# Another pipeline for the dense groups beside the attention: first-layer products at distance 2, projection at 3, squares to scaling at 4, a third buffer of transposed rows

## What was changed

The products of the first layer move from distance 1 to 2, the projection from 2 to 3, squares (2), inverse (2) and scaling (3) all to 4, the store from 3 to 5. The transposed rows get three buffers in place of two, and `copy_x` waits for the projection two groups back. The squares are written to the group's output buffer, in place of a buffer of their own, so they wait for the store of two groups back. The order within a step and the places of the attention's duties change with it.

```diff
@@ -1253,8 +1253,9 @@
 
         self.X, self.XT, self.MA, self.MB, self.OUT = (pair(w) for w in "X XT MA MB OUT".split())
         self.Y = pair("Y") if add_in_sbuf else None
+        self.XTs = self.XT if add_in_sbuf else [*self.XT, kit.sb(f"{name}_XT2", [T, C], F32, ctx)]
         self.t_bank, self.a_bank, self.b_bank, self.o_bank = (bank[:, 0:C] for bank in banks)
-        self.norm = Spread(kit, ctx, f"{name}_sp", n)
+        self.norm = Spread(kit, ctx, f"{name}_sp", n) if add_in_sbuf else None
         self.x_in, self.stored = ([kit.sem(f"{name}_{w}{b}") for b in range(2)] for w in ("x_in", "stored"))
         self.turned, self.xt, self.a_mul, self.a, self.b_mul, self.b, self.out_mul, self.y, self.x4 = (
             kit.sem(f"{name}_{w}") for w in "turned xt a_mul a b_mul b out_mul y x4".split())
@@ -1413,25 +1414,37 @@
             pe.wait_ge(self.b, g + 1)
             for j in range(G):
                 at = slice(j * T, (j + 1) * T)
-                self.nc.tensor.matmul(o[:, at], self.XT[b][:, at], k.ident[:, :], start=False, stop=False)
+                self.nc.tensor.matmul(o[:, at], self.XTs[g % 3][:, at], k.ident[:, :], start=False, stop=False)
                 self.nc.tensor.matmul(o[:, at], self.MA[b][:, at], k.wm2[:, 0, :], start=False, stop=False)
                 last = self.nc.tensor.matmul(o[:, at], self.MB[b][:, at], k.wm2[:, 1, :], start=False, stop=j == G - 1)
             last.then_inc(self.out_mul, 1)
         return stage
 
+    def hidden(self, pe):
+        def stage(g, h, b):
+            pe.wait_ge(self.xt, g + 1)
+            need(pe, self.a, g)
+            self.nc.tensor.matmul(self.a_bank, self.k.wm1[:, 0:D], self.XTs[g % 3][:, :], start=True, stop=True
+                                  ).then_inc(self.a_mul, 1)
+            need(pe, self.b, g)
+            self.nc.tensor.matmul(self.b_bank, self.k.wm1[:, D:2 * D], self.XTs[g % 3][:, :], start=True, stop=True
+                                  ).then_inc(self.b_mul, 1)
+        return stage
+
     def copy_x(self, act):
         def stage(g, h, b):
-            need(act, self.out_mul, g - 1)
+            need(act, self.out_mul, g - 2)
             act.wait_ge(self.turned, g + 1)
-            self.nc.scalar.activation(self.XT[b][:, :], self.t_bank, ACT.Copy).then_inc(self.xt, 1)
+            self.nc.scalar.activation(self.XTs[g % 3][:, :], self.t_bank, ACT.Copy).then_inc(self.xt, 1)
         return stage
 
     def spread(self, act):
         def stage(g, h, b):
             act.wait_ge(self.out_mul, g + 1)
             need(act, self.inverted, g - 1)
+            need(act, self.stored[b], h * 16)
             for j in range(G):
-                last = self.nc.scalar.activation(self.norm.square[:, j * D:(j + 1) * D], self.o_banks[b][:, j * D:(j + 1) * D],
+                last = self.nc.scalar.activation(self.OUT[b][:, j * D:(j + 1) * D], self.o_banks[b][:, j * D:(j + 1) * D],
                                                  ACT.Square, scale=D ** -0.5, accum_out=self.mean[b][:, j:j + 1])
             last.then_inc(self.summed, 1)
             act.wait_ge(self.summed, g + 1)
@@ -1449,8 +1462,6 @@
 
     def scale_on_act(self, act):
         def stage(g, h, b):
-            if not (isinstance(h, int) and h <= 0):
-                act.wait_ge(self.stored[b], h * 16)
             act.wait_ge(self.inverted, g + 1)
             for j in range(G):
                 at = slice(j * D, (j + 1) * D)
@@ -1462,7 +1473,7 @@
 
 def hosted(tail, stages, duties):
 
-    for s in range(tail.groups + 3):
+    for s in range(tail.groups + 5):
         for place, (lag, stage) in enumerate(stages):
             for duty in duties.get((s, place), ()):
                 duty()
@@ -1808,7 +1819,7 @@
         with nc.Block() as block:
             @block.sync
             def _(sp):
-                hosted(tail, [(0, tail.load(sp)), (3, tail.store(sp, out))], {})
+                hosted(tail, [(0, tail.load(sp)), (5, tail.store(sp, out))], {})
                 tail.finish(sp)
 
             @block.gpsimd
@@ -1823,7 +1834,7 @@
                     return duty
 
                 tail.prepare(pool)
-                hosted(tail, [(2, tail.invert_on_pool(pool))],
+                hosted(tail, [(4, tail.invert_on_pool(pool))],
                        {(16, 0): [add_own(0, 1)], (17, 0): [add_own(2, 3)], (18, 0): [add_own(4, 5)], (19, 0): [add_own(6)]})
 
             @block.scalar
@@ -1846,9 +1857,9 @@
                             ins.then_inc(out_took, 1)
                     return duty
 
-                hosted(tail, [(1, tail.copy_x(act)), (3, tail.scale_on_act(act)), (2, tail.spread(act)),
-                              (1, tail.relu(act, 0)), (1, tail.relu(act, 1))],
-                       {(9, 0): [exponentials], (17, 4): [take_beta(0)], (18, 1): [take_beta(1)], (18, 4): [take_beta(2)],
+                hosted(tail, [(1, tail.copy_x(act)), (4, tail.spread(act)), (2, tail.relu(act, 0)), (2, tail.relu(act, 1)),
+                              (4, tail.scale_on_act(act))],
+                       {(9, 4): [exponentials], (17, 1): [take_beta(0)], (17, 4): [take_beta(1)], (18, 1): [take_beta(2)],
                         (19, 1): [take_beta(3)], (20, 1): [take_beta(4)], (21, 1): [take_beta(5)], (22, 1): [take_beta(6)]})
 
             @block.vector
@@ -1915,9 +1926,9 @@
                             ins.then_inc(out_mul, 1)
                     return duty
 
-                hosted(tail, [(1, tail.turn(pe)), (2, tail.project(pe)), (1, tail.hidden(pe))],
-                       {(4, 0): [turn_scores], (5, 2): [scan], (8, 0): [scan], (12, 0): [scan], (14, 1): [scan],
-                        (17, 0): [weigh(0)], (17, 2): [weigh(1)], (18, 1): [weigh(2)], (18, 2): [weigh(3)],
+                hosted(tail, [(1, tail.turn(pe)), (2, tail.hidden(pe)), (3, tail.project(pe))],
+                       {(4, 1): [turn_scores], (5, 2): [scan], (8, 0): [scan], (12, 0): [scan], (14, 1): [scan],
+                        (16, 2): [weigh(0)], (17, 1): [weigh(1)], (17, 2): [weigh(2)], (18, 2): [weigh(3)],
                         (19, 2): [weigh(4)], (20, 2): [weigh(5)], (21, 2): [weigh(6)]})
```

## What the kernel has to compute

```python
# fourth layer; for a node without edges pooled = 0
h = (1.0 + eps) * node_feat + pooled
h = relu(_bn(h @ Wm1 + bm1, g1, b1, m1, v1)) @ Wm2 + bm2
x = _layernorm(x + _bn(h, g2, b2, m2, v2))

# second layer: the attention that runs beside it, on edges sorted by destination
ex = exp(score - segment_max(score, dst)[dst])
alpha = ex / segment_sum(ex, dst)[dst]
```

## Baseline

| | value |
|---|---|
| median of the runs | 2921.2 us |
| profiled execution, its own time | 2917.82 us |
| its span | 2916.1 us |
| busy, whole span: TensorE / VectorE / ScalarE / GpSimd | 79% / 70% / 62% / 60% |
| attention stage, 1510 to 1720 us: TensorE / VectorE / ScalarE / GpSimd busy | 154.31 / 106.66 / 116.03 / 74.47 us |
| granted TensorE clock there, share of full | 0.91 |
| first turning of a group, last products of the last projection | 1514.34, 1701.98 us |
| last scaled rows sent (issue), next stage's first load | about 1706, 1710.51 us |
| last VectorE factor of the attention | 1664.97 + 0.69 us |
| scan L554 on VectorE, mean of two | 7.62 us |
| power operation L1446 on GpSimd, mean of 25 | 1.35 us, 1.04 us in most of them |

### One profiled run, no edit

How to read it: one execution, slowest core, us unless ns; L and a number is a source line. 1 busy time by engine, 2 the same in 40 slices (tenths; PEclk the granted TensorE clock), 3 DMA queues, 4 the chain that set the end, 5 groups by cost and what they waited for, 6 DMA issues and landing times. The chain is left out here.

```text
span 2916.1 us, 62630 instructions
## 1 busy us (share of the span) xinstructions
PE 2312.1 (79%) x12841; PEld 1726.7 (59%) x12927; DVE 2037.4 (70%) x5247; ACT 1797.5 (62%) x7028; POOL 1749.2 (60%) x1802
## 2 busy tenths in 40 slices
PE   1588888888887566499987879887888868887886
PEld 1266666666665566465555668886666645565554
DVE  6699999999999688779985625554887733333333
ACT  0378888888887466655545656675777733444443
POOL 1266666667674777577744412224666637777776
PEclk9599999999999898899999999998999978889898
DMA  1067777777776676555541237885666632222221
GB/s 34 21 212 238 240 240 241 241 241 239 239 239 225 168 203 193 167 138 141 148 110 59 73 115 223 228 227 165 196 203 202 205 77 71 68 72 67 69 71 53
DMA packets 586428, 463.77 MB, mean 159 GB/s; under 512 B 104785, under 2 KB 482760, under 8 KB 586330
## 3 DMA queue, kind: packets, MB, share of 16 engines
q1 hardware_dynamic: 541992, 375.11, 42.1%
q0 software_dynamic: 43904, 87.26, 11.5%
q10 hardware_dynamic: 462, 0.60, 0.1%
HBM read 233.76 MB, written 231.34 MB: 159 GB/s over the span
## 5 line engine op out<-in xcount | busy, mean ns | idle before, releaser
L962 POOL DMA_INDIRECT dn_XS<-x,dn_ends x196 | 195.2, 996 | 235.1 <-PE dn_bank L1062 146.9
L840 POOL DMA_INDIRECT gi_XS<-tab,gi_src_now x196 | 205.8, 1050 | 101.8 <-issue 58.3
L822 POOL DMA_INDIRECT gc_XS<-tab,gc_src_now x196 | 202.6, 1034 | 102.1 <-PE gc_bank L759 60.7
L962 POOL DMA_INDIRECT dn_XD<-x,dn_ends x196 | 222.7, 1136 | 59.8 <-issue 59.8
L2168 POOL DMA_INDIRECT out<-gi_OUT,gi_now x196 | 214.4, 1094 | 59.7 <-issue 56.4
L1041 PE MATMUL dn_bank<-pair_mix,dn_YT 128*128 128x256 f32 x784 | 194.1, 390 | 49.1 <-DVE dn_YT L1143 49.0
L877 ACT ACTIVATE dn_sp_square<-dn_Y 128x128 f32<-128x128 f32 x784 | 230.0, 296 | 1.6 <-DVE dn_Y L1164 1.3
L822 POOL DMA_INDIRECT ga_XS<-tab,ga_src_now x196 | 186.4, 951 | 65.1 <-issue 57.7
L822 POOL DMA_INDIRECT s_XS<-tab,s_src_now x196 | 191.2, 976 | 56.1 <-issue 43.4
L857 DVE TENSOR_TENSOR_SCAN gi_AG<-same,gi_AG,gi_MS 128x512 f32<-128x512 f32 (+1 forms) x48 | 61.7, 1285 | 201.7 <-ACT gi_MS L2265 201.7
L1041 PEld LDWEIGHTS dn_bank<-pair_mix,dn_YT 128*128 128x128 f32 x784 | 140.9, 189 | 86.1 <-issue 40.0
(11 more groups left out here) (426 smaller groups left out, 8009.2 us busy)
## 6 DMA issues: line engine op xcount, KB each, us to landing
dn_X<-x SPq DMA_DIRECT2D x98, 256.0 KB
tab<-dn_X1R SPq DMA_DIRECT2D x98, 256.0 KB, 3.3
tab<-dn_H1R SPq DMA_DIRECT2D x98, 256.0 KB, 3.4
tab<-dn_X2R SPq DMA_DIRECT2D x98, 256.0 KB, 3.8
tab<-dn_X3R SPq DMA_DIRECT2D x98, 256.0 KB, 3.9
x_own<-dn_XD SPq DMA_DIRECT2D x98, 128.0 KB
tab<-dn_HR SPq DMA_DIRECT2D x98, 128.0 KB
s_XD<-tab SPq DMA_DIRECT2D x49, 256.0 KB
```

The costliest lines, as they stand in the source:

```text
L822: pool.indirect_dma_start(self.bufs[b][:, j * T:(j + 1) * T], None, self.table, bass.IndirectOffsetOnAxis(ap=self.now[b][:, j:j + 1], axis ...
L840: pool.indirect_dma_start(self.bufs[b][:, j * T:(j + 1) * T], None, self.table, bass.IndirectOffsetOnAxis(ap=self.now[b][:, j:j + 1], axis ...
L962: pool.indirect_dma_start(buf[b][:, j * T:(j + 1) * T], None, x, bass.IndirectOffsetOnAxis(ap=ends[b][:, j, which:which + 1], axis=0)).the ...
```

## On the chip

The kernel needs nearly the same time, 0.19% less.

The changed kernel takes 2915.24 us (median of 20 runs), the kernel before 2919.48 us in the same comparison: ratio 0.9981, 95% interval 0.9972 to 0.999, so it is faster by 2.9 to 8.2 us, 4.2 us by the medians. 2908 us was forecast. One of the 20 runs took 3517.26 us at a granted clock of 0.75; it is in the median and not in the interval.

The account below looks back on a forecast made before the run. The prediction took the dense groups, with TensorE held up by ScalarE, as the bound. Terms: 13 + 3 - 2 - 2 = 12 us, with a little for clock 13 us; 2921 - 13 = 2908 us, range 2899 to 2917.

Parts of the forecast that it names:

- Which row of work sets the end: Attention stage, 1510 to about 1709 us: the dense groups set the end, TensorE held up by ScalarE, not VectorE's chain.
- within 0.2%: Whole kernel: time within 0.2% of the kernel before, chance 0.12; faster by over 0.2% had 0.83, slower 0.05.
- The 0.6 us should go in nearly every step: Dense-group steps: projection takes activations of the step before, so TensorE's gap goes; 13 of 15.2 us credited.
- The two long waits stay in part: TensorE's 5.9 and 5.7 us waits for ScalarE, at a held power operation and the exponentials; 3 of 11.6 us credited.
- The rival, a held GpSimd operation that stops the scaling and then TensorE, at 20 us: Beside VectorE scans: five holds cost 4 us more each, only 13 us won back, giving 2928 us; slower had 0.05.
- The charge of 2 us for rows that TensorE reaches too early: At the scans' rows: shorter steps bring TensorE there before VectorE has the row, so it waits; 2 us charged.
- The one of 2 us for the deeper start: Start of the dense-group pipeline: one stage deeper, 2 us charged.
- 1 us for gaps that let the clock fall: TensorE's gaps let the clock fall; a little gain for that took the sum from 12 to 13 us.

## Afterwards

### Why the prediction was right in direction and too large in size

The main cause of the measured outcome: the projection's waits for ScalarE's second activation went, all 15.2 us of them, and an undisturbed step of the dense groups became 0.67 us shorter (5.72 to 5.05 us), but most of that came back elsewhere. Only some 9 of the 15.2 us were waits of regular steps. The rest stood behind an inverse deviation on GpSimd that is held beside VectorE's long operations, and it stayed under another name: TensorE's five long waits for ScalarE, at the held inverses and the exponentials, were 17.5 us before and are 17.7 us after, now all of them for the scaling. TensorE also took 4.2 us longer for the same products, at a lower clock. What is left is 2.6 us of the stretch, from the first turning of a group to the last products of the last projection.

The account, from the traces. In each row the first number of a sum is TensorE's idle time and the second its busy time, in the stretch with its last products.

| | old order | new order | won |
|---|---|---|---|
| full kernels | 38.0 + 150.5 us | 31.2 + 154.7 us | 2.6 us |
| GpSimd's inverse left out | 25.6 + 151.1 us | 21.2 + 151.2 us | 4.4 us |
| scans cut from 3584 to 128 columns | 25.3 + 150.9 us | 20.4 + 148.4 us | 7.4 us |

The other view is by place. Up to the column that TensorE hands back for the fourth scan the stretch took 105.3 us before and 106.6 us after; behind it 82.8 and 78.9 us. The pipeline is one stage deeper, so at that column the new order has one pair of first-layer products (1.72 us) and one projection (2.90 us) more still ahead of it, 4.6 us. For equal work it therefore won 8.5 us behind the scans (3.9 + 4.6) and lost 5.9 us beside them (1.3 + 4.6). With the inverse left out it won 5.1 us behind and lost 0.8 us beside; with the scans cut it won 4.8 us behind and 2.7 us beside. Part of the 8.5 us is the old order's last held inverse, whose wait of 2.40 us stands behind that column.

- **Which row of work sets the end.** Right: the prediction named the dense groups and not VectorE's chain. After the change the last factor of the attention is ready at 1659.0 us and the groups go on to the scaling past 1700 us. The time, 2915.24 us, lies inside the stated range of 2899 to 2917. It is faster, but the ratio of 0.9981 is a gain of 0.19%, so it fell just inside "within 0.2%", which had a chance of 0.12 against 0.83 for more; the interval reaches to both sides of that bound.
- **"The 0.6 us should go in nearly every step", 13 of 15.2 us.** This is the step that failed. The shorter step was real, 0.67 us, but the sum of 15.2 us was not made of regular steps alone: waits of 1.99, 2.07 and 2.40 us in it come behind a held inverse, and one of 1.09 us is the last. With the inverse left out, the old order waits 9.3 us for the second activation, no wait longer than 1.1 us; with the scans cut, 8.9 us. That is what could be credited. The new order then loses part of it where TensorE comes too early: with the scans cut, 1.6 us at the exponentials (6.65 against 5.05 us) and 2.4 us at the first row, and its idle time is 4.9 us less than the old order's.
- **"The two long waits stay in part", 3 us credited.** Missed: nothing was won. The long waits for ScalarE were 5.95, 1.99, 5.06, 2.07 and 2.40 us, 17.5 us; they became 2.38, 1.29, 6.78, 2.38 and 4.84 us, 17.7 us.
- **The rival, a held GpSimd operation that stops the scaling and then TensorE, at 20 us.** The mechanism is there, but in both orders: with the inverse left out the stretch fell by 11.7 us in the old order and by 13.5 us in the new one; with the scans cut, by 12.2 and 17.1 us. So the holds cost the new order 1.8 to 4.9 us more than the old, by one trace each. The timed runs put it at 2 to 5 us too: the medians stand 4.2 us apart in full, 8.8 us without the inverse and 6.4 us with the scans cut. That is a tenth to a quarter of the 20 us.
- **Where the new order loses more to the holds.** In these traces not in waits: with the inverse TensorE idles 10.0 us more in the new order and 12.4 us more in the old one. It is in busy time, 3.5 us against none. That this is low clock behind the waits for the scaling fits the rows (after the wait of 4.84 us products of the projection take 0.64 us in place of 0.39), but no run changed the clock there alone.
- **The charge of 2 us for rows that TensorE reaches too early** was twice too large: waits of 1.85 us at the first row and 1.79 us at the first factors, 3.6 us, against 0.71, 0.57 and 1.40 us before, 2.7 us. The one of 2 us for the deeper start was not measured by itself.
- **The clock.** The prediction added 1 us for gaps that let the clock fall. It went the other way: the granted clock in the stretch fell from 0.94 to 0.90 and the same products took 154.7 us in place of 150.5. TensorE waits 1.86 us at each of the four places where a scan's row goes out and its column comes back; the clock was at half behind all four in the new order, and behind one in the old. With eight small products put into each of these waits the clock stayed up behind them, 0.92 over the stretch, and the kernel's own products took about 150 us again (157.8 us busy, some 7.5 of it the added ones). But the stretch was 186.0 us against 185.5: the waits for the scaling grew from 17.7 to 21.4 us, and low clock now followed them.

The Trainium skill, page "SBUF — State Buffer", section "SBUF: two separate sides", says that a VectorE operation with two SBUF inputs and a GpSimd operation that reads SBUF share a port pair, and that whoever comes second is blocked for the whole instruction. The traces agree: the power operation of 1.04 us took 8.31 us beside a scan, and the one-input reciprocals of 3.35 us held none (the small GpSimd addition at 1632.81 in the kernel after took 0.23 us beside one).

What stays open: the timed runs give 2.9 to 8.2 us, the stretch of one trace each gives 2.6 us. The difference may lie in variation between executions or outside this stage; no run here tells. Why the scans cut short give the new order 3 us more than the inverse left out (7.4 against 4.4 us) is open too; by the sums above it is busy time, 148.4 against 151.2 us.

### What to carry to other kernels

A wait inside a regular step may be summed over the steps only after each entry is read by its place: here four places held 7.6 of 15.2 us. A wait that an order removes can come back as another: when the pipeline runs beside a second row of work with long operations, ask which late answer each engine meets next (here the scaling that empties one of two banks). And before a hold is blamed on a new order, take it out of the old one too: here it cost both nearly the same, 11.7 and 13.5 us. Compare idle and busy time apart, as what a lower clock costs stands in the second.

### What the runs showed of the hardware

- The same exchange of 1.86 us idle on TensorE left the clock at full behind three of four exchanges in the old order and let it fall to half behind all four in the new order (1.02 us became 2.07 us for a pair of 128x512 products). In the new order another wait, of 1.85 to 4.84 us, ends 0.2 to 5.2 us ahead of each exchange. That is no rule by itself: in the old order a wait of 2.07 us ended 4.7 us ahead of the third exchange, and the clock stayed at full behind it. Behind the old order's fourth exchange, where the clock was at half, TensorE had idled another 2.40 us. Eight 128x512 bf16 products in the gap took 1.89 us, did not delay the column, and the clock was at full behind all four exchanges (1.02 to 1.12 us for the pair).
- Not only the power operation is held: in the new kernel the small addition ahead of it took 4.98 us and 5.07 us beside scans where it takes 0.23 us alone. Nor are scans the only ones that hold it: the power operation took 4.76 us beside a subtraction of 3.89 us with two inputs in SBUF. The two lines below are of the kernel after, the first beside a scan, the second not.

```profile
1547.31 4.98 POOL L1456 TENSOR_SCALAR att_var<-att_mean 128x4 f32<-128x4 f32 x1 [8.37 <-ACT att_OUT L1447]
...
1556.20 0.23 POOL L1456 TENSOR_SCALAR att_var<-att_mean 128x4 f32<-128x4 f32 x1 [2.78 <-ACT att_OUT L1447]
```
